# One front block in place of four, and routing in five batches, in a hybrid image kernel on one core

## What was changed

The front becomes one block. SP issues the images in four parts of three tiles each, between the small constants and the positions, and then all weights. TensorE makes the mean from both halves by two accumulating matmuls; the variance comes from one matmul over the tile; ScalarE takes Ln and Exp. VectorE scales by g and the reciprocal root in one operation for each half, ScalarE scales the positions tile by tile, and VectorE adds them to half 0, GpSimd to half 1. ScalarE builds `ddiag` at the end. In the routing the variance and the root go the same way, the spreading matmuls are gone, and one matmul with [identity | gate weights] as the moving operand (136 columns) replaces transpose and gate; ScalarE copies both results out, and VectorE adds the two halves of the logits. The batches are 2, 3, 3, 3 and 1 tiles, and scatters begin at step 8. The loops of `choose` and `place` are otherwise the same, on the batch's own width.

```diff
@@ mamba_input @@
...
+        def load_x(n):
+            b, at = divmod(n * PART * T, L)
+            sp.dma_start(k.X[:, :, n * PART * T:(n + 1) * PART * T],
+                         A["x"][b].rearrange("(k p) n -> p k n", p=P)[:, :, at:at + PART * T]).then_inc(x_in[n], 16)
+        load_x(0)
+        sp.dma_start(k.mean_w[:], A["c_mean"]).then_inc(mean_in, 16)
         sp.dma_start(gb[:], A["l0_ln"]).then_inc(pos_in, 16)
         sp.dma_start(pscale[:], A["L0_conv_pos_scale"].rearrange("(o n) -> o n", o=1)
                      .broadcast_to([P, 1])).then_inc(pos_in, 16)
+        load_x(1)
+        sp.dma_start(pos[:], A["c_pos"]).then_inc(pos_in, 16)
+        load_x(2)
+        load_x(3)
+        sp.dma_start(k.ident[:], A["c_ident"]).then_inc(const_in, 16)
+        sp.dma_start(k.group_w[:], A["c_group"]).then_inc(const_in, 16)
...
-for b in range(NB):
-    norm_image(nc, k, b, k.eps5, k.X[:, :, b * L:(b + 1) * L])
-with nc.Block() as block:
+        sp.wait_ge(padded, 1)
+        for b in range(NB):
+            sp.dma_start(k.xi_dram[b, :, :, L:L + HALO], w.pad[:]).then_inc(pad_out, 16)
+        sp.wait_ge(pad_out, 16 * NB)
+    @block.gpsimd
+    def _(pool):
+        pool.memset(w.pad[:], 0.0).then_inc(padded, 1)
+        for s in range(NV + 4):
+            if 2 <= s <= NV + 1:
+                v = s - 2
+                pool.wait_ge(squared, v + 1)
+                pool.tensor_tensor(sq[:, v % DEEP, 0, :], sq[:, v % DEEP, 0, :], sq[:, v % DEEP, 1, :], ALU.add)\
+                    .then_inc(sq_summed, 1)
+            if s >= 4:
+                v = s - 4
+                pool.wait_ge(scaled, v + 1)
+                pool.wait_ge(pos_done, KC * min(v + 1, NT))
+                n = tile(v)[:, 1, :]
+                pool.tensor_tensor(n, n, pos[:, 1, v % NT * T:(v % NT + 1) * T], ALU.add)
+    @block.tensor
+    def _(pe):
+        pe.wait_ge(mean_in, 16)
+        for s in range(NV + 1):
+            if s < NV:
+                if s % PART == 0:
+                    pe.wait_ge(x_in[s // PART], 16)
+                if s >= DEEP:
+                    pe.wait_ge(centered, s - DEEP + 1)
+                for c in range(KC):
+                    mm = pe.matmul(k.PS[:, s % DEEP, :T], k.mean_w[:], tile(s)[:, c, :], start=(c == 0),
+                                   stop=(c == KC - 1))
+                mm.then_inc(mean_ready, 1)
+            if s >= 1:
+                v = s - 1
+                pe.wait_ge(sq_summed, v + 1)
+                if v >= DEEP:
+                    pe.wait_ge(logged, v - DEEP + 1)
+                pe.matmul(k.PS[:, DEEP + v % DEEP, :T], k.mean_w[:], sq[:, v % DEEP, 0, :], start=True, stop=True)\
+                  .then_inc(var_ready, 1)
     @block.scalar
     def _(act):
-        act.wait_ge(pos_in, 48)
-        for c in range(KC):
-            act.activation(pos[:, c, :], pos[:, c, :], ACT.Identity, bias=gb[:, c, 1:2], scale=pscale[:])\
-               .then_inc(pos_done, 1)
+        act.preload_act_table_set("natural_log_exp_and_others")
+        act.wait_ge(eps_set, 1)
+        for s in range(NV + 1):
+            if s < NV:
+                act.wait_ge(centered, s + 1)
+                if s >= DEEP:
+                    act.wait_ge(var_ready, s - DEEP + 1)
+                act.activation(sq[:, s % DEEP, :, :], tile(s), ACT.Square).then_inc(squared, 1)
+            if s >= 1:
+                v = s - 1
+                act.wait_ge(var_ready, v + 1)
+                if v >= DEEP:
+                    act.wait_ge(scaled, v - DEEP + 1)
+                act.activation(rstd[:, v % DEEP, :], k.PS[:, DEEP + v % DEEP, :T], ACT.Ln, bias=k.eps5[:])\
+                   .then_inc(logged, 1)
+                act.drain()
+                act.activation(rstd[:, v % DEEP, :], rstd[:, v % DEEP, :], ACT.Exp, scale=-0.5).then_inc(inverted, 1)
+            if 2 <= s < 2 + NT:
+                if s == 2:
+                    act.wait_ge(pos_in, 48)
+                for c in range(KC):
+                    at = pos[:, c, (s - 2) * T:(s - 1) * T]
+                    act.activation(at, at, ACT.Identity, bias=gb[:, c, 1:2], scale=pscale[:]).then_inc(pos_done, 1)
         act.wait_ge(params, 160)
+        act.wait_ge(const_in, 32)
+        for d in range(2):
+            for j in range(JD):
+                act.activation(w.ddiag[:, d, j, :], k.ident[:], ACT.Copy, scale=w.vec[:, d, j, 1:2])
...
+        for s in range(NV + 3):
+            if s < NV:
+                dve.wait_ge(mean_ready, s + 1)
+                mean = k.PS[:, s % DEEP, :T].rearrange("p (o t) -> p o t", o=1).broadcast_to([P, KC, T])
+                dve.tensor_tensor(tile(s), tile(s), mean, ALU.subtract).then_inc(centered, 1)
+            if 2 <= s <= NV + 1:
+                v = s - 2
+                if v == 0:
+                    dve.wait_ge(pos_in, 48)
+                dve.wait_ge(inverted, v + 1)
+                for c in range(KC):
+                    n = tile(v)[:, c, :]
+                    op = dve.scalar_tensor_tensor(n, n, gb[:, c, 0:1], rstd[:, v % DEEP, :], ALU.mult, ALU.mult)
+                op.then_inc(scaled, 1)
+            if s >= 3:
+                v = s - 3
+                dve.wait_ge(pos_done, KC * min(v + 1, NT))
+                dve.wait_ge(scaled, v + 1)
+                n = tile(v)[:, 0, :]
+                dve.tensor_tensor(n, n, pos[:, 0, v % NT * T:(v % NT + 1) * T], ALU.add)
...
@@ route_images @@
-    QV = 3
-    QT_ = QV * TT
-    NQ = NV // QV
+    BATCH = (2, 3, 3, 3, 1)
+    NQ = len(BATCH)
+    QT_ = max(BATCH) * TT
+    WIDE = P + NE
+    SCATTER = BATCH[0] + 6
+    def last(q):
+        return sum(BATCH[:q + 1]) - 1
+    def width(q):
+        return BATCH[q] * TT
+    def slots(q):
+        return slice((last(q) + 1 - BATCH[q]) * TT, (last(q) + 1) * TT)
+    def batch_at(s, lag):
+        return [q for q in range(NQ) if last(q) + lag == s]
...
                 def scatter(t):
-                    if t % QT_ == 0:
-                        pool.wait_ge(slot_done, t // QT_ + 1)
-                        pool.wait_ge(t_done, t + QT_)
-                        if t == 0:
-                            pool.wait_ge(k.buf_clear, 16 * (ZN + ZY))
+                    for q in range(NQ):
+                        if t == slots(q).start:
+                            pool.wait_ge(slot_done, q + 1)
+                            pool.wait_ge(t_done, slots(q).stop)
+                    if t == 0:
+                        pool.wait_ge(k.buf_clear, 16 * (ZN + ZY))
...
-                    if s >= 2 * QV + 3:
+                    if s >= SCATTER:
                         for t in range(TT):
-                            scatter(TT * (s - 2 * QV - 3) + t)
-                for t in range(TT * (NV + 2 - 2 * QV - 3), TM):
+                            scatter(TT * (s - SCATTER) + t)
+                for t in range(TT * (NV + 2 - SCATTER), TM):
...
-                            pe.wait_ge(normalized, v - 1)
...
+                            pe.wait_ge(logged, v - 1)
+                        pe.matmul(k.PS[:, 2 + v % 2, :T], k.mean_w[:], sq[:, v % DEEP, 0, :], start=True, stop=True)\
+                          .then_inc(var_ready, 1)
                     if s >= 3:
                         v = s - 3
-                        q, r = divmod(v, QV)
                         pe.wait_ge(normalized, v + 1)
                         if v == 0:
                             pe.wait_ge(gate_in, 64)
-                        if r == 0 and q >= 2:
-                            pe.wait_ge(slot_done, q - 1)
+                            pe.wait_ge(turn_set, 1)
                         for t in range(TT):
                             n, at = TT * v + t, (v % NT) * T + t * P
                             if n >= 2:
                                 pe.wait_ge(t_done, n - 1)
                             for i in range(KC):
...
+                                mm = pe.matmul(k.PS[:, 4 + n % 2, i * WIDE:(i + 1) * WIDE], k.N[:, i, at:at + P],
+                                               turn_w[:, i, :], start=True, stop=True)
                             mm.then_inc(t_ready, 1)
...
+                    for q in batch_at(s, 5):
+                        count(q)
...
-                            act.wait_ge(spread, v - DEEP + 1)
-                        act.activation(rstd[:, v % DEEP, :], k.PS[:, 2 + v % 2, 0:TT], ACT.Sqrt, bias=k.eps5[:])\
...
+                            act.wait_ge(normalized, v - DEEP + 1)
+                        act.activation(rstd[:, v % DEEP, :], k.PS[:, 2 + v % 2, :T], ACT.Ln, bias=k.eps5[:]).then_inc(logged, 1)
+                        act.drain()
+                        act.activation(rstd[:, v % DEEP, :], rstd[:, v % DEEP, :], ACT.Exp, scale=-0.5).then_inc(inverted, 1)
                     if s >= 3:
                         for n in range(TT * (s - 3), TT * (s - 2)):
                             act.wait_ge(t_ready, n + 1)
-                            act.activation(XT[:, n, 0:C], k.PS[:, 4 + n % 2, 0:C], ACT.Copy).then_inc(t_done, 1)
```

(53 more changed lines are left out.)

268 lines of the change are left out of this document (69 added, 199 removed).

## What the kernel has to compute

```python
# layer 0, front: layer norm over channels, scaled by g, plus positions
pos = concat([sin(sinu), cos(sinu)], -1) * pos_scale
h = _layernorm(seq, ln_g, ln_b) + pos       # (x - m) * rsqrt(v + 1e-5) * g + b
# layer 3, routing: one expert for a token, at most C tokens for an expert
logits = x @ gate_w + gate_b                # x = _ln_t(t), E = 8 experts
probs = softmax(logits); idx = argmax(probs); prb = probs[idx]
pos = (cumsum(one_hot, axis=0) * one_hot).sum(-1) - 1
buf = zeros((E, C, D)).at[idx, pos].set(x, mode="drop")
```

## The kernel as it stood

| | us |
|---|---|
| median of 3 runs | 5524.17 |
| lowest, highest of them | 5510.8, 5525.89 |
| the profiled execution | 5475.16 |
| its span, first to last instruction | 5473.4 |
| front, up to the first instruction of `mamba_chunks` | 96.70 |
| routing, first sum to last scatter (4914.35 to 5074.87) | 160.5 |

### Profiler output for the unedited kernel

One profiled execution on the slowest core, in us unless ns is written; L12 is line 12 of the kernel. 1 busy time (PEld: TensorE's weight loads), 2 busy tenths in 40 slices (PEclk: granted clock), 3 DMA queues, 4 the chain that ended last, 5 costly groups with the idle time before them and its releaser, 6 DMA issues. The chain is left out here.

```text
span 5473.4 us, 50928 instructions
## 1 busy us (share of the span) xinstructions
PE 4687.1 (86%) x14598; PEld 2576.3 (47%) x14599; DVE 3435.9 (63%) x5112; ACT 2153.0 (39%) x3497; POOL 2324.6 (42%) x2114
## 2 busy tenths in 40 slices
PE   5787788988778888699899899596999899996898
PEld 3333333433333333255455555374555555555576
DVE  2899999999999999859479365374232101003232
ACT  2665666656566666332232222211222222122232
POOL 3888898888888888502101200371000000003111
PEclk8999999999999999899999999798999999995899
DMA  2534434443344444200100100210112000000222
GB/s 83 156 115 140 139 119 129 134 132 114 117 152 128 129 128 129 79 31 0 56 31 0 47 4 1 64 17 15 59 44 90 3 0 2 0 20 26 64 73 94
DMA packets 222219, 391.87 MB, mean 72 GB/s; under 512 B 35987, under 2 KB 205753, under 8 KB 217117
## 3 DMA queue, kind: packets, MB, share of 16 engines
q1 hardware_dynamic: 213852, 383.83, 22.1%
q0 software_dynamic: 8128, 5.27, 0.6%
HBM read 337.13 MB, written 58.23 MB: 72 GB/s over the span
## 5 line engine op out<-in xcount | busy, mean ns | idle before, releaser
L934 POOL TENSOR_TENSOR DBU<-DU,BB 128x461 f32<-128x461 f32 (+1 forms) x1280 | 1372.6, 1087 | 298.6 <-DVE PS L978 286.2
L624 PE MATMUL PS<-G,ident 128*128 128x461 f32 (+1 forms) x2560 | 1151.5, 577 | 371.8 <-DVE G L989 369.1
L978 DVE TENSOR_TENSOR_SCAN PS<-PS,HC,DBU 128x461 f32<-128x461 f32 (+1 forms) x1024 | 1151.1, 1170 | 5.5 <-ACT PS L796 5.3
L796 ACT ACTIVATE PS<-DT,alog 128x461 f32<-128x461 f32 (+1 forms) x1280 | 825.3, 645 | 720.6 <-DVE PS L978 719.7
L624 PEld LDWEIGHTS PS<-G,ident 128*128 128x128 f32 x2560 | 458.0, 192 | 1028.9 <-DVE G L989 800.9
L989 DVE TENSOR_TENSOR G<-PS,CB 128x461 f32<-128x461 f32 (+1 forms) x1280 | 788.0, 627 | 7.8 <-PE PS L624 7.8
L3051 DVE TENSOR_TENSOR X<-X,PS 128x768 f32 x12 | 11.5, 954 | 555.1 <-PE PS L3018 555.1
L3007 PE MATMUL PS<-QT,N 128*128 x864 | 311.9, 488 | 4.9 <-SPq L57 2.5
L1367 POOL TENSOR_TENSOR X<-X,FF x12 | 40.4, 3370 | 639.3 <-ACT EV L1362 639.3
L3018 PE MATMUL PS<-AT,XT 128*128 128x384 f32 x864 | 310.4, 486 | 0.0
L978 DVE TENSOR_TENSOR_SCAN PS<-PS,DBU 128x461 f32<-128x461 f32 (+1 forms) x256 | 271.8, 1107 | 58.7 <-POOL DBU L934 56.6
(11 more groups left out here) (438 smaller groups left out, 7379.7 us busy)
## 6 DMA issues: line engine op xcount, KB each, us to landing
BB<-proj_dram SPq DMA_DIRECT2D x256, 461.0 KB, 4.1
CB<-proj_dram SPq DMA_DIRECT2D x64, 922.0 KB, 6.0
BB<-proj_dram SPq DMA_DIRECT2D x64, 460.0 KB, 4.7
ew<-in_l_w SPq DMA_DIRECT2D x16, 1024.0 KB, 6.7
CB<-proj_dram SPq DMA_DIRECT2D x16, 920.0 KB, 5.9
w_fc<-in_l_w_fc SPq DMA_DIRECT2D x4, 2048.0 KB, 11.7
XI<-xi_dram SPq DMA_DIRECT2D x8, 928.0 KB, 4.9
xi_dram<-XI SPq DMA_DIRECT2D x8, 922.0 KB, 6.6
```

Source lines behind the costliest of these rows:

```text
L624: pe.matmul(PS[:, j, :wide(g)], k.ident[:], G[:, S % 4, :wide(g)], start=False, stop=(n == DS - 1))\
L796: act.activation(DA(S), DT[:, j, :wide(g)], ACT.Exp, scale=w.alog[:, chunk(g)[1], j, n:n + 1]).then_inc(da_done, 1)
L934: pool.tensor_tensor(DBU[:, S % 4, :wide(g)], DU[:, j, :wide(g)], BB[:, 2 * u + n % 2, :wide(g)], ALU.mult).then_inc(dbu_done, 1)
L978: dve.tensor_tensor_scan(flow(HS(S), g), flow(DA(S), g), flow(DBU[:, S % 4, :wide(g)], g), start, ALU.mult, ALU.add).then_inc(h_done, 1)
```

## Forecast, written ahead of the run

Bounds: late-loaded images and about 27 us per image in the front, GpSimd's waits for slots in the routing. Gains of 44 and 47 make 91 us: 5524 - 91 = 5433, range 5395 to 5478.

## Measured

New time over old: 0.9849, so faster.

The changed kernel took 5434.89 us (median of 4 runs, 5427.96 to 5446.6) where the kernel before took 5520.69 beside it (5510.8 to 5525.89): a ratio of 0.9849, interval 0.9824 to 0.9873, 85.8 us less. The forecast was 5433, range 5395 to 5478.

What follows compares the result with a forecast made beforehand.

Steps and rivals of the forecast that it cites:

- rival (2): Front and routing: VectorE and GpSimd slow each other, some 5 us more in each; gain 81, 5443 us; chance 0.08.
- rival (5): Front: the images' first part lands with the rest, near 15 us; 8 us less gain, 5441 us; chance 0.04.
- both hidden, with 0.45 us to spare: Front, per tile: VectorE's 2.45 us and GpSimd's 2.0 us of additions stay within the pace set by ScalarE's work.
- ScalarE's 2.9: Front: ScalarE's time per tile for the first six tiles, while it also scales positions, 2.9 us.
- the later 2.65: Front, after the first six tiles: two tiles take 5.3 us from mean to variance and next mean, 2.65 each.
- three pairs of copies of 0.6, 3.8: Routing at 2.4 GHz: ScalarE's work sets a tile's time, 1.97 us plus three pairs of copies, 3.8 us.
- The two waits that I named: Routing: gaps in GpSimd's scatters at two places, the waits for batches 1 and 2, 12 to 14 us.
- (3): Routing: GpSimd never waits after the first slots; routing 72 us less, gain 116, 5408 us; chance 0.06.
- (4): Routing gains nothing: five waits of the present length, 20.6 us each, make 103 us; gain 44, 5480 us; chance 0.05.
- (6): Routing: kernel slower, GpSimd's waits for slots growing to 134 us, 27 each over five batches; chance 0.02.
- Rival (1): Front and routing: the clock stays at 1.2 GHz in both; gain 34 + 36 = 70, 5454 us; chance 0.12.
- The carried offset: Whole kernel: the median of the runs stays 49.0 us above the profiled execution, so 5384 us profiled becomes 5433.

Runs made afterwards that it cites:

- Experiment 2: Two profiles against the changed kernel (`mamba_chunks` starts at 58.3 us): front's root written to PSUM, start 54.8; GpSimd's front work given to TensorE and VectorE, start 51.1.
- experiment 3: Changed kernel with a third PSUM bank for the routing's turned tiles: first scatter 36.9 us after the first sum instead of 40.5, routing 117.2 us instead of 122.3.

## Review

### Why the prediction was right, point by point

**The size.** The two stretches gave 82.7 us (38.4 and 44.3) where I had 91. The timed gain of 85.8 can't tell these apart: its interval allows 70 to 97 us, so that by time alone rival (2) with its 81 fits as well as the forecast. That 5434.89 lies within 2 us of 5433 is partly luck, and the mechanism is to be judged by the stretches.

**The front's size.** The first matmul came at 6.38 (forecast 6.7), so rival (5) is out. Square 3 came at 20.29 (21.0), but by two errors that cancelled: TensorE's instructions had their lengths of 2.4 GHz from variance 0 at 12.4 us on, sooner than the 15.5 that I took, and VectorE then stood 2.69 us for the positions. The step that failed is that VectorE's work "is 2.45, GpSimd's two additions 2.0: both hidden, with 0.45 us to spare". From square 3 to 11 I had 22.5 us and it took 28.3; that 5.8 is the whole miss of the front. Undisturbed, VectorE's work is 0.94 + 2 x 0.60 + 0.55 = 2.69 us a tile, which leaves 0.2 beside ScalarE's 2.9 and nothing beside the later 2.65; the rest up to 3.54 is rival (2)'s mechanism, for which my price was 3.2. Experiment 2 shows it in two ways: take one of the two SBUF operands away and only those instructions recover; take GpSimd away and all do. Behind this stands the Trainium skill's "GPSIMD Engine Reference", Specifications, that VectorE's instructions with two SBUF inputs contend with GpSimd: the trace agrees, with 0.92 against 0.61 us, and 0.94 for the subtraction that reads PSUM.

The trace of before had shown the price, and I had read past it. In the last block of its front `ddiag` on GpSimd (L303) ran beside VectorE's scalings with two SBUF operands (L295); by source line, ns minimum/median/maximum:

```profile
L303 POOL TENSOR_SCALAR ddiag<-ident,vec x8: 603/1640/3012, 82.5 to 93.2; 128x128 f32<-128x128 f32 x8
...
L295 DVE SCALAR_TENSOR_TENSOR X<-X,gb,pos x4: 2618/2719/2725, 84.8 to 92.6; 128x2304 f32<-128x2304 f32 x4
```

The four `ddiag` steps that began before VectorE's first scaling took 0.60 to 0.62 us; the four behind them took 2.66 to 3.01, each ending 0.5 us behind a scaling. Here GpSimd stood and VectorE did not, so the 0.5 us that I took from VectorE's row was the price of the engine that lost next to nothing. The Trainium skill's "Trainium Architecture — The Big Picture", in "What this means for kernel authors", calls it an exclusive lock and not a split of bandwidth; these four steps, each waiting for a whole scaling, fit that. In the routing it hardly came up: 23 of GpSimd's 24 sums kept 0.99 to 1.02 us, so rival (2)'s 5 us there did not happen.

**The positions.** They landed when VectorE's wait for them ended, at 18.25 instead of 14.4:

```profile
18.25 1.14 DVE L279 SCALAR_TENSOR_TENSOR X<-X,gb,rstd 128x384 f32<-128x384 f32 x2 [2.69 <-DMA pos<-in_c_pos]
```

That cost VectorE 2.69 us of standing ahead of subtraction 3. In front of them the core's transfers moved only 129 GB/s from 6 to 8 us, against 399 to 459 from 8 to 14, and the 0.5 KB of `pscale` took 7.6 us to land; whether the one makes the other was not tried. With a semaphore of their own for the parameters the front was 0.4 to 0.9 us shorter (50.3 to 50.7 against 51.1), which is less than the 1.5 us by which equal fronts differ: that it helps is not shown.

**The end of the front.** From square 11 to `mamba_chunks` 9.7 us against 9.0: the last additions run to 56.6, and the block took 1.7 more to close (1.5 forecast). Three slips of the working change nothing: 50.8 and 1.5 make 52.3 and not 52.5, the bound at 1.2 GHz is 62.1 and not 62.4, and by its own terms the first scatter comes 36 us earlier than before and not 40 (it came 30 earlier).

**The routing's start.** Mean 3 was done 12.3 us after the first sum (12 forecast). From there to mean 7 I had 16 us and it took 22.1, mean 7 ending at 34.4 instead of 28:

```profile
4923.16 0.81 PE L3285 MATMUL PS<-xs,mean_w 128*128 128x384 f32 x2
...
4944.50 1.61 PE L3285 MATMUL PS<-xs,mean_w 128*128 128x384 f32 x2
```

The term "ScalarE's: 1.97 and three pairs of copies of 0.6, 3.8" for a tile was mis-sized. Not an engine but a loop sets 4.72: mean, subtraction, square, Ln and Exp, copy of the first turned tile, third turning, next mean. Two PSUM banks close it (experiment 3).

**The rest of the routing.** First scatter 6.0 us after mean 7 (6.3 forecast), batch 1 at 29.6 (31.6 or 28.7), batch 2 at 53.7 (59 or 52), end at 81.8 (86 or 79, 85 taken). Here the working held, and its 3 us in the other direction paid for half of the late start: 44.3 against 47. The two waits that I named were there, 11.45 and 8.81 us (12 to 14 forecast); the last batch's, which I had called covered, was 1.86. Rivals (3), (4) and (6) are out: the waits behind the first scatter were 22.1 us, neither none nor 20 each.

**The clock.** Rival (1) had 1.2 GHz throughout both stages. The front's granted clock was 1.00 from 12.4 to 38 us, 0.57 to 42 and 0.81 after that, and VectorE set the pace all the same. The routing's was 0.71 on the mean, 0.81 and 0.94 in the first 33 us and 0.50 to 0.84 in pieces of 15 us after that, between the two levels that I had priced (end at 86 or 79).

**The carried offset.** "The median of the runs is 49.0 above it; I carry that along" gave the right number on a picture that was wrong: the offset is not fixed. It was 49 for before and 7 for after, mostly (35.6 of 42 us) because the profile of before holds a short middle; the forecast for the profiled execution, 5384, missed by 44 us. That a stretch left alone changes its length is what I had named as the way to fail; it happened between the two profiles, and not in the medians. Shown: under equal work the stretch is longer where the granted clock is lower, and the gains of the parts add up in timed runs. Open: why both profiles of before lie at the short end, and what starts the standing in which the clock falls.

### What to carry to other kernels

Before calling an engine hidden, check which of its operands lie in SBUF while GpSimd computes on SBUF too: here one operand in PSUM took 3.5 us off the front, and a GpSimd that stood still 7.2. When a price is read from a row, look at what ran beside it, and at whether the other engine paid. A tile's pace can be a loop through waits and buffers and not the busiest engine; follow the buffer count. A wait in an in-order list also delays what stands behind it: taking the sums out of GpSimd's list shortened the waits behind the first scatter from 22.1 to 13.5 us. An earlier first scatter went with a later last one in both pairs of runs here; why is not shown.

### What the runs showed that I had not expected

While GpSimd issues scatters back to back, VectorE's chain of tiny steps sometimes stalls with nothing to wait for that the profile shows. The last `place` of after, timeline of VectorE:

```profile
5015.45 0.18 DVE L3396 TENSOR_TENSOR POS<-PS,PF 128x24 f32<-128x24 f32 x1 [2.40 <-issue]
5016.18 0.17 DVE L3399 COPY PF<-PF 128x8 f32<-128x8 f32 x1 [0.54 <-issue]
...
5018.30 0.18 DVE L3402 TENSOR_REDUCE red<-POS 128x3 f32<-128x24 f32 x1 [1.87 <-issue]
```

That `place` took 11.7 us (5011.94 to 5023.60), the one before it, beside scatters too, 3.7. In after it cost GpSimd 1.86 us; in the version with 2, 3, 3, 3, 1 and no sums on GpSimd, four of ScalarE's last copies stood 3 to 7 us each in such a run of scatters, ahead of the wait of 11.61. For three of them the view names a transfer of weights, of which none was under way. The cause was not tried and stays open.
